# Two semaphores by group parity, in place of three by even and odd store, for the scattered stores of an expert layer

## The edit

Before, the even stores (k = 0, 2) of every group count on `e_even`, and the odd ones on `e_odd` of the group's parity. After, all four stores of a group count on `e_st` of the group's parity. The waits are rewritten to match: GpSimd waits for the semaphore of its own parity and then for the other one, VectorE for that of its parity alone, and SyncE at the end for both.

```diff
-        e_even = sem("e_even")
-        e_odd = [sem(f"e_odd{u}") for u in range(2)]
+        e_st = [sem(f"e_st{u}") for u in range(2)]
...
-            sp.wait_ge(e_even, 16 * (NBLK * SLOT // P) // 2)
-            for st in e_odd:
-                sp.wait_ge(st, 16 * (NBLK * SLOT // P) // 4)
+            for st in e_st:
+                sp.wait_ge(st, 16 * (NBLK * SLOT // P) // 2)
...
             def e_back(g, u):
                 pool.wait_ge(e_y, g + 1)
-                wait(pool, e_even, g * (8 * KB))
+                wait(pool, e_st[u % 2], (g - u % 2) * 32)
                 pool.sem_inc(go, 1)
-                wait(pool, e_odd[u % 2], (g - u % 2) * (4 * KB))
+                wait(pool, e_st[1 - u % 2], (g + u % 2) * 32)
                 pool.sem_inc(go, 1)
                 for k in range(KB):
                     pool.indirect_dma_start(YD, bass.IndirectOffsetOnAxis(yi[:, u % 4, k:k + 1], 0),
-                                            yb[:, u % 4, k, :], None).then_inc(e_odd[u % 2] if k % 2 else e_even, 16)
+                                            yb[:, u % 4, k, :], None).then_inc(e_st[u % 2], 16)
...
             def e_out(g, u):
                 dve.wait_ge(e_down, g + 1)
-                wait(dve, e_even, (g - 3) * (8 * KB))
-                dve.sem_inc(go, 1)
-                wait(dve, e_odd[u % 2], (g - 2 - u % 2) * (4 * KB))
-                dve.sem_inc(go, 1)
+                wait(dve, e_st[u % 2], (g - 2 - u % 2) * 32)
                 dve.tensor_copy(yi[:, u % 4, :], xb.bitcast(U32)[:, u, :, D])
```

## The program it belongs to

```python
def _L1_ffn_ref(x, Wr, br, W1, b1, W2, b2):
    xf = x.reshape(-1, D)
    logits = xf @ Wr + br
    topk_logits, topk_idx = jax.lax.top_k(logits, TOP_K)
    gates = jax.nn.softmax(topk_logits, axis=1)
    combine = jnp.zeros((T, E), xf.dtype).at[jnp.arange(T)[:, None], topk_idx].add(gates)
    out = jnp.zeros((T, W2.shape[-1]), xf.dtype)
    for e in range(E):
        h = jax.nn.relu(xf @ W1[e] + b1[e])
        y = h @ W2[e] + b2[e]
        out = out + combine[:, e:e + 1] * y
    return out.reshape(Bx, Sx, -1)
```

## Baseline

| | |
|---|---|
| median of 3 | 2388.73 us |
| range | 2386.86 to 2388.79 us |
| profiled execution | 2388.73 us, span 2386.9 us |
| busy: TensorE matmul, VectorE, ScalarE, GpSimd | 75%, 70%, 46%, 45% of the span |
| granted TensorE clock, mean | 0.797 |
| GpSimd in the indirect stores of line 1505 | 224 stores, 216.0 us busy, 125.2 us idle before them |

### Profiler output for the unedited kernel

How to read it: one execution, slowest core, us unless ns; L and a number is a source line. 1 busy time by engine, 2 the same in 40 slices (tenths; PEclk the granted TensorE clock), 3 DMA queues, 4 the chain that set the end, 5 groups by cost and what they waited for, 6 DMA issues and landing times. The chain is left out here.

```text
span 2386.9 us, 55645 instructions
## 1 busy us (share of the span) xinstructions
PE 1789.2 (75%) x17723; PEld 1391.9 (58%) x17723; DVE 1672.1 (70%) x5137; ACT 1109.7 (46%) x3614; POOL 1064.7 (45%) x846
## 2 busy tenths in 40 slices
PE   5888887999999999999999637667433332876760
PEld 2367776777777777777777425555322221866660
DVE  0057773588888888888888669999588884544443
ACT  2477772344444444444444249887312111654540
POOL 0046660134444444444443432222277776566663
PEclk9789996799999999999999558988655555555555
DMA  9910000000000000000000000000600002211114
GB/s 299 273 66 0 0 0 1 2 2 2 2 0 0 0 0 0 0 0 0 0 0 1 1 1 1 1 0 0 197 22 21 22 22 92 49 47 46 49 36 171
DMA packets 79642, 84.93 MB, mean 36 GB/s; under 512 B 53792, under 2 KB 68256, under 8 KB 78240
## 3 DMA queue, kind: packets, MB, share of 16 engines
q1 hardware_dynamic: 66064, 66.50, 9.7%
q0 software_dynamic: 13312, 13.85, 1.8%
q10 hardware_dynamic: 144, 3.15, 0.4%
HBM read 55.78 MB, written 27.69 MB: 35 GB/s over the span
## 5 line engine op out<-in xcount | busy, mean ns | idle before, releaser
L1505 POOL DMA_INDIRECT expert_rows<-arena x224 | 216.0, 964 | 125.2 <-issue 90.8
L1114 ACT ACTIVATE arena<-PS 128x384 f32<-128x384 f32 (+2 forms) x376 | 162.4, 450 | 210.1 <-PE PS L667 67.7
L1642 DVE TENSOR_REDUCE XR<-PS 128x2 f32<-128x192 f32 (+2 forms) x768 | 173.8, 280 | 104.8 <-PE PS L700 104.8
L1490 POOL DMA_INDIRECT routed_rows<-XR,SLu x192 | 209.0, 1089 | 81.0 <-issue 74.2
L700 PE MATMUL PS<-arena 32*128 32x96 f32 (+2 forms) x3072 | 234.2, 285 | 0.0
L1361 ACT ACTIVATE XR<-arena 128x257 f32 x448 | 150.6, 406 | 140.0 <-DVE arena L2051 102.5
L700 PEld LDWEIGHTS PS<-arena 32*128 32x128 f32 x3072 | 198.4, 192 | 20.6
L1436 POOL TENSOR_TENSOR arena<-arena,mhalf 96x16 f32<-96x16 f32 x32 | 93.3, 2916 | 241.5 <-DVE arena L1688 241.5
L1150 ACT ACTIVATE XR<-PS 128x256 f32<-128x256 f32 x512 | 167.3, 380 | 67.1 <-PE PS L715 66.9
L1114 ACT ACTIVATE XR<-PS 128x384 f32<-128x384 f32 (+1 forms) x160 | 83.5, 523 | 222.1 <-PE PS L734 167.7
L1646 DVE TENSOR_TENSOR XR<-PS,XR 128x192 f32<-128x192 f32 (+2 forms) x768 | 172.4, 278 | 0.0
(11 more groups left out here) (309 smaller groups left out, 4734.3 us busy)
## 6 DMA issues: line engine op xcount, KB each, us to landing
arena<-in_x_dram SPq DMA_DIRECT2D x32, 784.0 KB, 10.4
arena<-in_t_experts_dram SPq DMA_DIRECT2D x8, 1028.0 KB, 12.2
routed_rows<-zt SPq DMA_DIRECT2D x14, 528.0 KB, 6.4
arena<-routed_rows SPq DMA_DIRECT2D x56, 132.0 KB
expert_rows<-arena POOLq DMA_INDIRECT x224
WP<-in_t_pack_dram SPq DMA_DIRECT2D x1, 3428.5 KB, 20.0
mixed_rows<-Hb SPq DMA_DIRECT2D x4, 768.0 KB, 15.3
routed_rows<-XR,SLu POOLq DMA_INDIRECT x192, 2.2
```

Source lines behind the costliest of these rows:

```text
L1114: return act.activation(dst, src, ACT.Identity, **kw)
L1490: pool.indirect_dma_start(XD, bass.IndirectOffsetOnAxis(SLu[:, u, k, b:b + 1], 0), XG[:, u, b, k, :], None).then_inc(scat[u], 16)
L1505: pool.indirect_dma_start(YD, bass.IndirectOffsetOnAxis(yi[:, u % 4, k:k + 1], 0), yb[:, u % 4, k, :], None).then_inc(e_odd[u % 2] if k % ...
L1642: dve.tensor_reduce(negmax[:, p, j, :], PS[:, S_:S_ + 2, S_AT[j]:S_AT[j] + QB * (j + 1)], AX_X, ALU.max, negate=True).then_inc(b_max, 1)
```

## On the chip

Slower: a run takes 2.5% more time than it did.

| | before | after |
|---|---|---|
| median | 2388.76 us (4 runs) | 2449.74 us (4 runs, 2443.28 to 2456.15) |
| ratio | | 1.0251, 95% interval 1.0226 to 1.0277 |
| profiled execution | 2388.73 us, span 2386.9 us | 2461.87 us, span 2460.1 us |
| first to last indirect store of the expert layer | 323.5 us | 384.1 us |
| of that, 55 steps from a group's last store to the next group's first | 105.6 us, 1.92 each | 164.6 us, 2.99 each |

A forecast was written before the change was run, and what follows sets the result against it. The prediction took GpSimd's indirect stores as the bound: steps between groups grow from 2.02 us to 2.37 + 0.94 = 3.31 us, 55 x 1.29 is 71 us, taken as 70 on 2389 us, giving 2459 us, range 2443 to 2473.

The forecast's parts named there:

- GpSimd's stores bound the stage: Expert layer's indirect stores: GpSimd issues 224 in 323.5 us, VectorE waits for their landings; nothing moves ahead or behind.
- the regrouped semaphores move the wait from the third store to the fourth: GpSimd, between groups: a group's first store waits for k = 3 of the group just issued; 1.29 us more per step.
- VectorE's condition is the same and its saved wait is off the path: VectorE still waits for everything up to four groups back; it loses one wait and one increment, off the path.
- The size, 71 us by the sum: Added time between groups: 55 steps of 1.29 us more each are 71 us, taken as 70.
- a landing at 2.37 us after the start of a store: Indirect stores: average landing after a store's start, from landings of 2.16 to 2.57 us; part of the 3.31 us step.
- 0.94 us from the landing to the next store: GpSimd, between groups: from a landing at 2185.79 us to the next store at 2186.73 us; part of the 3.31 us step.
- The step before, 2.02 us: Kernel before, between groups: 323.5 us less 212 us for 168 inner steps leaves 111 us for 55 steps, 2.02 each.
- k = 2 and k = 3 might land together and make the change free: Rival, a group's last two stores: in-order queue lands them mostly together, kernel stays at 2389 us; within 0.2% had chance 0.03.

## Review

### Why the prediction was right, and which of its terms were off

The main cause: the first store of each group now waits until the last store of the group before it has landed, and the 1.26 us that GpSimd needs to issue that last store no longer cover a part of a landing. A step from group to group grew from 1.92 to 2.99 us. 55 times the 1.07 us is 59.0 us, with 1.6 us inside the groups 60.6 us, and the medians differ by 61.0 us. A kernel with the old semaphores and nothing changed but GpSimd also waiting for that last store took 2449.83 us, against 2449.74 us for the change and 2390.96 us for the kernel before beside it.

- **That GpSimd's stores bound the stage, so that their delay goes to the end in full:** right. The stage grew by 60.6 us and the kernel by 61.0. With the wait for the group just issued taken out altogether the kernel took 2356.32 us, 35 us less than the kernel before beside it, so it works in both directions.
- **That the regrouped semaphores move the wait from the third store to the fourth, and that this is all that counts:** right, by the 2449.83 us of the kernel with the old semaphores and the added wait. With the new semaphores and VectorE's single wait kept, but GpSimd's wait for the last group removed, the kernel took 2356.32 us.
- **That VectorE's condition is the same and its saved wait is off the path:** right. The stage took 384.1 us both with VectorE as before and as after. VectorE's waits for landings grew with it, from 145.6 to 204.4 us with its code unchanged; it was released by the same stores and cost nothing.
- **The size, 71 us by the sum:** about 12 us too large, by two terms. The prediction took a landing at 2.37 us after the start of a store and 0.94 us from the landing to the next store, 3.31 us in all. Measured was 2.99 us. In the trace of the kernel after, the last of the 16 increments of a group's last store comes 2.21 us after the start of that store (mean of the 55 groups that are waited for; the median is 2.16), and the next store starts 0.78 us later. So each of the two terms was 0.16 us too large. The 2.37 us lie between the 2.16 and 2.57 us of two stores that were read before, of which the second had landed late: over the third stores of the kernel before the median is 2.14 us. The restart took 0.85 to 0.97 us in the kernel before, 0.90 on average. There another wait and another increment of `go` stood behind the wait that ended last, 0.20 us from the landing at 2185.79 us to the end of the last of them; after, only one increment of `go` stands there, and in the kernel with the added wait, which also has one, this stretch took 0.04 us.
- **The step before, 2.02 us:** a tenth too large. It was got by taking all 168 inner steps at 1.26 us, though seven of them took 1.4 us or more (3.08 us twice, 2.24 us once). Read step by step it is 1.92 us. This made the added time smaller by some 5.5 us and so, by luck, hid a part of the first error: with 3.31 and 1.92 us the sum would have been 76 us.
- **That k = 2 and k = 3 might land together and make the change free:** did not happen. In the trace of the kernel before the fourth store of a group landed 1.28 us after the third (median), as far apart as their starts. Had they landed together, the step could not have grown by 1.07 us, nor would it have fallen from 1.92 to 1.28 us when the wait moved from the third store to the second.

The prediction said that in the kernel before the fourth store covers a part of the third store's landing, but it did not say what the rest cost: that kernel already paid for its wait at every group. In its profile the usual gap between groups was put down to issue:

```profile
2225.45 0.96 POOL L1505 DMA_INDIRECT expert_rows<-arena  x1 [0.30 <-issue]
2226.72 0.96 POOL L1505 DMA_INDIRECT expert_rows<-arena  x1 [0.31 <-issue]
2228.47 0.96 POOL L1505 DMA_INDIRECT expert_rows<-arena  x1 [0.79 <-issue]
2229.73 0.96 POOL L1505 DMA_INDIRECT expert_rows<-arena  x1 [0.30 <-issue]
```

The rows are the third and the fourth store of a group and the first two of the next. The 0.79 us in the third row, against 0.30 us in the others, belong to a restart behind a landing. The trace's semaphore records show it: the third store, begun at 2225.45, lands at 2227.59, the wait on `e_even` ends 0.04 us later, the increment of `go` behind the wait on `e_odd` ends at 2227.73, and the next store starts 0.74 us behind that. The fourth store was busy until 2227.68. So the landing had come when the engine fell idle, no wait is named, and yet the next store starts 0.88 us behind the landing. It is so at all 55 gaps: the wait ends 0.03 to 0.04 us behind the landing and the next store starts 0.74 to 0.76 us behind the last increment, and in 40 of them the landing came before the fourth store ended. From the start of the awaited store to the next group's first it is 1.26 + 1.74 = 3.00 us in the kernel before and 2.91 us in the kernel after. With the wait on the second store the landing, 2.14 us after that store's start (median), has come before the fourth store starts, 2.53 us after it, and the gap is 0.30 us. The forecasts for the kernel that waits for the second store and for the one without the wait took 1.74 us as the least that a step can be; they were wrong by 0.48 us at 55 steps, 26 us.

The Trainium skill, page "DMA: Bandwidth & Descriptors", section "Anatomy of one DMA — SWDGE (gpsimd) path", gives a DMA on this path a fixed time of about 2.0 us, and says that most of it is the wait for the target memory to confirm the last byte. This case agrees in the total: the shortest landings here came 2.1 us after the start of a store of 32 KB (128 rows of 256 B), and neighbouring stores overlapped freely. How the 2.1 us divide, no run here shows.

Open stays why VectorE's wait stands at line 2026 in the profile after, with a releaser that isn't named, and why that execution began the stage 13.4 us late.

### What to carry to other kernels

Where one engine issues a train of asynchronous stores, ask of each wait which store it ends on, and how many issues lie between that store and the wait: here a landing and the restart take 2.9 to 3.0 us and an issue 1.26 us, so two stores issued behind the awaited one hide it and one or none does not (1.28, 1.92 and 2.99 us per step). Assigning stores to semaphores sets this even when the number of waits falls. And compare an idle time named "issue" with the same engine's smallest one: 0.79 against 0.30 us was a hidden wait. With the 15 gaps in which the wait was named it cost this kernel 35 us.

### What was not expected of the hardware

GpSimd's indirect stores run back to back at 1.26 us each (0.96 us busy, 0.30 us between) when nothing holds the sequencer, across groups and semaphore waits that are already met. Where the wait was still unmet when GpSimd's sequencer reached it, the next store started 0.78 us behind the landing in the kernel after (one increment of `go` between) and 0.85 to 0.97 us behind it in the kernel before (two increments and a wait between), 0.74 us of it after the last semaphore instruction. In the kernel before this left a gap of 0.79 us in the rows shown, 0.5 us more than that of a train, even where the engine itself was busy until just after the landing.
